# First cross attention with values in column groups and scores ahead of its jobs, and weighted sums and memory in one loop

## The chip, the core and the metric

The kernel runs on one core of a Trainium2 chip. Its engines are TensorE (PE, with its weight loads as PEld), VectorE (DVE), ScalarE (ACT) and GpSimd (POOL); SyncE (SP) issues most of the transfers. The metric is the device time of one execution in microseconds.

## What is computed

Six layers act on x, which has 32 sequences ("batches" below) of 128 tokens and 128 channels; behind each the sum is normalized over the channels. The change touches the second, the end of the third and the fourth. Cut to these:

```
# second layer: masked cross attention, 16 heads of 8 channels, 77 keys a batch
q = decoder_output @ wq_w + wq_b
k = encoder_output @ wk_w + wk_b
v = encoder_output @ wv_w + wv_b
score = jnp.einsum('bhqd,bhkd->bhqk', q, k) / jnp.sqrt(...KEY_SIZE...)
score = score * mask
score = jnp.where(score == 0, jnp.float32(NEG_INF), score)
alignment = jax.nn.softmax(score, axis=-1)
context = jnp.einsum('bhqk,bhkd->bhqd', alignment, v)
heads = context @ wo_w + wo_b
# third layer: its last step, for each token's two experts
out = out + comb[:, e:e + 1] * oe
return h + out.reshape(B, S, H)
# fourth layer: reads from a decaying memory (M: decay by distance, masked causally)
v = out32 @ W_write.T
S = jnp.einsum('bcd,bed->bce', r, w)
intra = jnp.einsum('bce,bed->bcd', S * M, vv)
return out + alpha * (reads @ W_read.T).astype(out.dtype)
```

The two other layers that matter for the order of the work are the expert tiles (third layer) before the weighted sums, and a second cross attention behind the memory.

## The kernel before

Each engine runs a program of its own, written out by hand, and waits on semaphores. The 32 batches are worked on in 8 groups (NG) of 4 (GB). x lies twice in SBUF: x_tok with tokens on the partitions, x_T with channels. The order of the stages is ret (first layer), x0 (first cross attention), dense, route and tiles (experts), mix (weighted sums), memory, x1 (second cross attention), select and experts (last layer).

**First cross attention.** A batch is two half units u of 8 heads. For one unit: TensorE makes the scores (L484) into two banks; VectorE multiplies with the mask (L544, `masked`), forms the negative (L554, `negative`) and its minimum over the keys (L561, `lowest`); GpSimd subtracts the minimum and spreads the 77 keys over three windows of 27 (L698, `shifted`); TensorE turns the windows (L495); ScalarE takes the exponential (L649). For one batch TensorE then makes the values and the sums (L511) into bank 6; for each pair of batches VectorE takes the reciprocal of the sums (L569) and multiplies (L575).

Bank 7 serves all other work one job after another: per group the projections "q" (L457) and "k" (L459), three values jobs "V0", "V1", "V2" (L464), the output projection "out" (L469) and the renewal of x_T. Each is drained by ScalarE (L623, L628, L639, L641) or, for "out", by VectorE in `add_up` (L170, then statistics L141 and L145) before the next may start. `jobs7` gives each batch a first and a second job. A values job multiplies W("x0_v") by windows of the context that stand four times side by side (tile c_rep, 128 columns a window), which SyncE loads from ctx_win, 768 KB a group (L735). TensorE's order for batch b is

```
if 0 <= 2 * b - 1 < NU:
    turn_shifted(2 * b - 1)
if first:
    job7(*first)
if b + 1 < NB:
    scores(2 * b + 2)
    scores(2 * b + 3)
if 0 <= b - 1 < NB:
    values(b - 1)
if b < NB:
    turn_shifted(2 * b)
if second:
    job7(*second)
```

GpSimd adds the output bias to the four tiles of a group at once (L720), in the group's second batch, and computes the normalization's factors (L150, L152, L705, L708) in the third batch of the next.

**Weighted sums and memory.** In `mix_*`, for each group: SyncE brings the two expert results from DRAM (L1836), ScalarE scales the first (L1865), VectorE adds both to x_tok (L170, L1846) and takes statistics, GpSimd makes the factors, ScalarE normalizes (L1873), TensorE turns the tiles and ScalarE renews x_T (L1879). `moe_left` lets all engines wait for the last renewal. Then `memory_*` prepares a mask from decay (ScalarE's exponentials and logarithm with table loads, L1350 to L1356), the product wc of two weights, tables for x1 and its factor lambda (L1057 to L1063), and runs its own loop over the groups: products of x_T with wc (L1323) and of x_T with itself one token back (L1330), the mask (L1388), the product of both (L1341), add and statistics on VectorE, normalization on VectorE (L158), turn and renewal of x_T (L1369).

## Time and profile before

| | |
|---|---|
| three runs | 1299.98 us median (1294.05 to 1306.83) |
| the profiled execution | 1302.84 us, its span 1301.0 us |
| mean granted TensorE clock | 0.838 of full speed |
| busy in the span | PE 76%, PEld 62%, DVE 56%, ACT 48%, POOL 47% |
| the chain that ended last, by engine | PE 55%, DVE 22%, POOL 8%, issue 7%, ACT 4%, DMA 2% |

Times in a trace are microseconds from the span's start. The granted clock is 1.00 at 2.4 GHz and 0.50 at 1.2 GHz. A row of the order in time gives start, duration, engine, line, operation, what it writes and reads, how many instructions were merged, and in brackets the idle time before it with what ended it. The matmul of two float32 operands is issued as two passes, so that a job of four matmuls shows as x8.

### The profile page before, as it was taken

How to read it: one execution, taken by the hardware profiler on the slowest of the kernel's cores; microseconds unless marked ns; L12 is line 12 of the kernel's file. 1: busy time of each engine (PE TensorE's matmuls, PEld its weight loads, DVE VectorE, ACT ScalarE, POOL GpSimd, SP SyncE). 2: the span in 40 equal slices, each digit the busy share in tenths (PEclk: the TensorE clock that was granted, in tenths of full speed). 3: DMA queues.
4: the chain of work that ended last, by engine and by line, in shares of the span. 5: the costliest groups of instructions: out<-in, count | busy, mean ns of one | idle time of the engine just before them, and what ended most of it. 6: DMA issues, size and time to landing. Idle time of an engine off the chain costs nothing.

```text
span 1301.0 us, 33707 instructions
## 1 busy us (share of the span) xinstructions
PE 985.5 (76%) x13132; PEld 801.1 (62%) x13132; DVE 722.3 (56%) x2048; ACT 618.3 (48%) x1269; POOL 608.5 (47%) x810
## 2 busy tenths in 40 slices
PE   8966888888758359999992679999999993137830
PEld 4435556666547149999991668888888882035510
DVE  3667597888858753333337464555555543752214
ACT  2324445555335037777767424566656651004504
POOL 0004365555534137777664444566555421007884
PEclk9977798999867569999995777999999995558965
DMA  9101110000001001111114500010100001002345
GB/s 388 60 1 45 68 51 25 26 26 2 2 1 57 9 13 50 47 46 50 45 36 129 175 8 3 10 26 10 26 26 20 20 19 32 1 2 49 42 63 168
DMA packets 53883, 61.07 MB, mean 47 GB/s; under 512 B 9681, under 2 KB 47060, under 8 KB 52320
## 3 DMA queue, kind: packets, MB, share of 16 engines
q1 hardware_dynamic: 43488, 45.79, 10.7%
q0 software_dynamic: 10240, 13.12, 5.0%
q8 instruction: 108, 1.77, 0.6%
q14 instruction: 47, 0.39, 0.1%
HBM read 42.11 MB, written 17.30 MB: 46 GB/s over the span
## 4 chain that ended last, share of the span: by engine, by line
PE 55%; DVE 22%; POOL 8%; issue 7%; ACT 4%; DMA 2%; SPq 0%; ACTq 0%; DVEq 0%; POOLq 0%
PE ps L943 7%; PE ps L1737 5%; PE ps L875 5%; PE ps L1743 5%; PE ps L1756 5%; DVE stats L141 4%; PE ps L901 3%; PE ps L877 2%; POOL x_d L698 2%; PE ps L495 2%; PE ps L511 2%; DVE x_tok_sb L170 2%; PE ps L244 2%; POOL choice_odd_sums L2219 2%; POOL rstd L152 2%
## 5 line engine op out<-in xcount | busy, mean ns | idle before, releaser
L1008 DVE TENSOR_REDUCE x_peak<-ps 128x4 f32<-128x308 f32 x256 | 110.5, 473 | 122.6 <-PE ps L877 122.4
L698 POOL TENSOR_TENSOR x_d<-x_r,x_m 128x648 f32<-128x648 f32 x64 | 105.4, 1647 | 88.2 <-DVE x_m L561 87.1
L875 PE MATMUL ps<-x_kB,x_qT 32*128 32x256 f32 x512 | 132.5, 445 | 1.4 <-issue 0.8
L901 PE MATMUL ps<-x_qT,x_kB 32*128 32x128 f32 (+1 forms) x1280 | 125.8, 317 | 0.1
L150 POOL TENSOR_SCALAR veps<-mv 128x4 f32<-128x4 f32 x64 | 20.3, 317 | 213.8 <-DVE mv L145 213.7
L1797 DVE TENSOR_TENSOR tile_h<-tile_g,ps 128x512 f32<-128x512 f32 x72 | 49.5, 688 | 118.6 <-PE ps L1743 118.6
L1129 ACT ACTIVATE x_pT<-ps 128x512 f32<-128x512 f32 x128 | 76.3, 597 | 69.2 <-PE ps L898 68.6
L649 ACT ACTIVATE x_pT<-ps 128x768 f32<-128x768 f32 x64 | 51.9, 811 | 103.5 <-PE ps L495 103.3
L901 PEld LDWEIGHTS ps<-x_qT,x_kB 32*128 32x128 f32 (+1 forms) x1280 | 97.2, 188 | 2.5 <-issue 2.4
L1824 POOL DMA_INDIRECT moe_y<-tile_y,rt_dst x72 | 73.0, 1014 | 45.6 <-issue 31.0
L1810 POOL DMA_INDIRECT tile_x<-moe_rows,rt_src x72 | 70.3, 976 | 27.4 <-issue 21.0
L877 PEld LDWEIGHTS ps<-x_kB,x_qT 32*128 32x128 f32 x512 | 79.6, 198 | 3.2
L495 PE MATMUL ps<-mats_sb,x_d 128*128 128x128 f32 x384 | 58.5, 291 | 30.3 <-POOL x_d L698 20.4
L1737 PE MATMUL ps<-tile_xT,tile_w 128*128 128x128 f32 x576 | 77.2, 277 | 1.1 <-ACT tile_xT L1765 1.1
L1743 PE MATMUL ps<-tile_xT,tile_w 128*128 128x128 f32 x576 | 76.9, 277 | 0.0
L1756 PE MATMUL ps<-expert_w,tile_h 128*128 x576 | 76.4, 275 | 0.0
L875 PEld LDWEIGHTS ps<-x_kB,x_qT 32*128 32x128 f32 x512 | 63.7, 195 | 16.0 <-issue 8.5
L898 PE MATMUL ps<-x_mT,x_less 32*128 32x128 bf16 (+1 forms) x640 | 73.5, 220 | 0.0
L166 PE MATMUL ps<-mats_sb,x_tok_sb 128*128 128x128 f32 x156 | 32.1, 341 | 53.0 <-ACT x_tok_sb L1873 29.4
L495 PEld LDWEIGHTS ps<-mats_sb,x_d 128*128 128x128 f32 x384 | 43.0, 146 | 47.0 <-POOL x_d L698 40.0
L1737 PEld LDWEIGHTS ps<-tile_xT,tile_w 128*128 128x128 f32 x576 | 70.9, 194 | 1.7 <-ACT tile_xT L1765 1.7
L1743 PEld LDWEIGHTS ps<-tile_xT,tile_w 128*128 128x128 f32 x576 | 71.0, 194 | 0.0
(363 smaller groups left out, 2698.4 us busy)
## 6 DMA issues: line engine op xcount, KB each, us to landing
x_ctx<-ctx_win SPq DMA_DIRECT2D x8, 768.0 KB, 4.5
moe_y<-moe_y SPq DMA_DIRECT2D x16, 256.0 KB, 3.4
expert_w<-w_T SPq DMA_DIRECT2D x3, 1024.0 KB, 8.8
x_T_sb<-x_T SPq DMA_DIRECT2D x2, 1024.0 KB, 8.0
x_tok_sb<-x_tok SPq DMA_DIRECT2D x1, 2048.0 KB, 14.2
expert_w<-gate_T SPq DMA_DIRECT2D x1, 2048.0 KB, 20.9
expert_w<-up_T SPq DMA_DIRECT2D x1, 2048.0 KB, 25.0
expert_w<-down_T SPq DMA_DIRECT2D x1, 2048.0 KB, 28.9
```

The costliest lines, as they stand in the source:

```text
L495: ins = e.transpose(ps[:, 4 + n, T * S:(T + 1) * S], c_d[:, u % 2, T, 4 * n:4 * n + 4, :].rearrange("p j k -> p (j k)"), ident)
L698: e.tensor_tensor(c_d[:, u % 2, :, :, 0:WIN], windows(u), c_m[:, u % 2, :].unsqueeze(1).unsqueeze(3).broadcast_to([P, 3, 8, WIN]), ALU.sub ...
L875: e.matmul(to[:, :, 0:64].rearrange("p j (t k) -> p j t k", t=2), q_g, first, start=True, stop=True)
L877: e.matmul(to[:, :, 64:SK], q_g, rest, start=True, stop=True).then_inc(A.nat_full, 1)
L898: ins = e.matmul(ps[0:rows_T, 2 + g, at * S:(at + 1) * S], keys_of(a_less, g, T), a_mT[32 * g:32 * g + 32, b % 2, :], start=False, stop=True)
L901: e.matmul(ps[0:rows_T, 2 + g, at * S:(at + 1) * S], keys_of(a_kB[:, G % 2, i, :], g, T), a_qT[32 * g:32 * g + 32, G % 2, i * S:(i + 1) * ...
L943: ins = e.matmul(ps[ch, 6, dest], xmask[rows_T, m, ch] if summing else a_V[rows_T, G % 2, v, i, ch], a_pT[rows_T, b % 2, g, T, :], start=T ...
L1008: e.tensor_reduce(a_peak[:, b % 2, g, 4 * att:4 * att + 4], ps[:, QUERY_BANKS[u % 3], 0:4 * SK].rearrange("p (j k) -> p j k", j=4), AX.X, ...
L1129: ins = e.activation(a_pT[:, b % 2, gs, T:T + 2, :], ps[:, 2 + 2 * pair:4 + 2 * pair, 0:2 * S].rearrange("p g (t q) -> p g t q", t=2), ACT ...
L1737: ins = e.matmul(ps[:, bg, k * P:(k + 1) * P], tile_w[:, j % 2, 0, k * P:(k + 1) * P], xgT[:, j % NX, :], start=True, stop=True)
L1743: ins = e.matmul(ps[:, bg + 1, k * P:(k + 1) * P], tile_w[:, j % 2, 1, k * P:(k + 1) * P], xgT[:, j % NX, :], start=True, stop=True)
L1756: ins = e.matmul(ps[:, 4 + t % 2, 0:C], hT[:, t % 2, k * P:(k + 1) * P], chunk(down_f, k, at[t]), start=k == 0, stop=k == KC - 1)
```

## The change

In the first cross attention a values job no longer reads repeated windows. It multiplies, for each batch and each of four column groups of the array, the context itself (27 keys, the stationary operand) by 32 of the channels; so 16 matmuls of 27x32 in the place of 4 of 128x128, and the tile c_rep, the input ctx_win and its loads go. The drain (L639) becomes an activation with a scale that zeroes rows counted twice. The scores stand ahead of a batch's first job; "out" moves from the third batch's first job to the second batch's second, and V1 and V2 to the third batch; `add_up` stands ahead of `masked(2 * b + 1)` instead of behind the batch; the bias is added two tiles at a time in the second and the fourth batch; at the start k comes before q, and 6 fillers are left of 16.

`mix_*` and `memory_*` become `mixed_*`, one loop in which group k's weighted sum runs beside the memory of group k - 3. The masks and wc are prepared during dense and route; x1's tables stand at the loop's start on GpSimd, its k projection and lambda in the loop. `moe_left` is gone. The weights of the last layer are loaded, and the zeros written, behind the last expert results. Two unused tiles (mem_gap, moe_gap) keep buffers of both loops apart in SBUF.

```diff
-            jobs = ((("q", G + 1), ("k", G + 1)), (("V0", G + 1), ("V1", G + 1)), (("out", G - 1), ("V2", G + 1)),
+            jobs = ((("q", G + 1), ("k", G + 1)), (("V0", G + 1), ("out", G - 1)), (("V1", G + 1), ("V2", G + 1)),
                     (("renew", G - 2), None))[i]
...
-                    if what == "V0":
-                        e.wait_ge(x0_in[G % 2], 16 * (G // 2 + 1))
+
+                    k0 = STEP * int(what[1])
+                    channels = W("x0_v").rearrange("c (g j d) -> c g j d", g=4, j=4)
                     for i in range(GB):
-                        ins = e.matmul(ps[:, 7, i * C:(i + 1) * C], c_rep[:, G % 2, i, int(what[1]), :], W("x0_v"),
-                                       start=True, stop=True)
+                        for j in range(4):
+                            ins = e.matmul(ps[32 * j:32 * j + WIN, 7, 32 * i:32 * i + 32].rearrange(
+                                "k (g d) -> k g d", g=4), ctx_T[:, G * GB + i, k0:k0 + WIN], channels[:, :, j, :],
+                                start=True, stop=True)
...
+            job7("k", 0)
             job7("q", 0)
-            job7("k", 0)
-            keep_busy(e, 3, 16)
+            keep_busy(e, 3, 6)
...
-                if first:
-                    job7(*first)
                 if b + 1 < NB:
                     scores(2 * b + 2)
                     scores(2 * b + 3)
+                if first:
+                    job7(*first)
                 if 0 <= b - 1 < NB:
                     values(b - 1)
...
+                if i == 2 and 0 <= G - 1 < NG:
+                    add_up(G - 1)
                 if b < NB:
                     masked(2 * b + 1)
                     lowest(2 * b)
                     negative(2 * b + 1)
-                if i == 2 and 0 <= G - 1 < NG:
-                    add_up(G - 1)
...
-                        ins = e.copy(dst[:, :, :, j, :], src[:, :, :, j, :])
+                        ins = e.activation(dst[:, :, :, j, :], src, ACT.Copy, scale=counted[rows_j, 8 * j:8 * j + 1])
...
-                if i == 1 and G < NG:
-                    e.tensor_tensor(x_tok[:, group(G), :], x_tok[:, group(G), :],
-                                    rows[:, 0:1, :].broadcast_to([P, GB, C]), ALU.add).then_inc(X.biased, 1)
+                if i % 2 == 1 and G < NG:
+                    two = slice(b - 1, b + 1)
+                    e.tensor_tensor(x_tok[:, two, :], x_tok[:, two, :],
+                                    rows[:, 0:1, :].broadcast_to([P, 2, C]), ALU.add).then_inc(X.biased, 1)
```

The joined loop's orders, as the new code has them for VectorE, TensorE and ScalarE:

```diff
+            for k in range(NG + 4):
+                if 0 <= k - 3 < NG:
+                    masked_products(k - 3)
+                if k < NG:
+                    weighted_sum(k)
+                if k == 0:
+                    x1_vector(e, early="sums")
+                if 0 <= k - 4 < NG:
+                    normalize(e, AT_MEM[k - 4], k - 4, x_tile(k - 4), x_tile(k - 4)).then_inc(normed, 1)
+                if 0 <= k - 3 < NG:
+                    remembered(k - 3)
+                if k == 2:
+                    x1_vector(e, early="lambda")
...
+            for k in range(NG + 5):
+                if 0 <= k - 3 < NG:
+                    outputs(k - 3)
+                if 0 <= k - 1 < NG:
+                    turn_sums(k - 1)
+                if 0 <= k - 5 < NG:
+                    turn_back(k - 5)
+                if k == 2:
+                    e.wait_ge(emptied("k", 0), empties("k", 0) + 1)
+                if 0 <= k - 1 < NG:
+                    written_and_read(k - 1)
+                if k == 1:
+                    x1_tensor(e, early=("k",))
...
+            scale(0)
+            for k in range(NG + 5):
+                if 0 <= k - 1 < NG:
+                    normalized(k - 1)
+                if k + 1 < NG:
+                    scale(k + 1)
+                if 0 <= k - 1 < NG:
+                    renew_sums(k - 1)
+                if 0 <= k - 5 < NG:
+                    renew_back(k - 5)
+                if 0 <= k - 1 < NG:
+                    written(k - 1)
+                if k == 1:
+                    x1_scalar(e, early=True)
```

TensorE in the first cross attention, before: from the q job of the first batch of a group to the first turn of the third (x_d are the shifted windows, x_pT the exponentials, x_ctx the repeated context).

```order
L457 MATMUL ps<-x_T_sb,proj_sb 128x512
L484 MATMUL ps<-x_kB,x_qT 128x308 x4
L511 MATMUL ps<-x_pT,x_V 32x128 x12
L511 MATMUL ps<-x_pT,xmask_sb 32x128 x12
L495 MATMUL ps<-mats_sb,x_d 128x128 x6
L459 MATMUL ps<-ctx_T_sb,proj_sb 128x308
L495 MATMUL ps<-mats_sb,x_d 128x128 x6
L464 MATMUL ps<-proj_sb,x_ctx 128x128 x4
L484 MATMUL ps<-x_kB,x_qT 128x308 x4
```

The same place in the changed kernel.

```order
L485 MATMUL ps<-x_kB,x_qT 128x308 x4
L455 MATMUL ps<-x_T_sb,proj_sb 128x512
L512 MATMUL ps<-x_pT,x_V 32x128 x12
L512 MATMUL ps<-x_pT,xmask_sb 32x128 x12
L496 MATMUL ps<-mats_sb,x_d 128x128 x6
L457 MATMUL ps<-ctx_T_sb,proj_sb 128x308
L496 MATMUL ps<-mats_sb,x_d 128x128 x6
L485 MATMUL ps<-x_kB,x_qT 128x308 x4
L464 MATMUL ps<-proj_sb,ctx_T_sb 27x32 x16
```

The scores (L484, now L485) stand ahead of q (L457, now L455) and of V0 (L464), while the values (L511, now L512) stand where they stood, behind both.

ScalarE behind the last expert tile in the changed kernel (moe_y are the experts' results, x_lw the terms of lambda, x_kT the first keys of x1, mem_v the memory's products).

```order
L1901 ACTIVATE moe_y<-moe_y,rt_weight 128x128 x8
L1909 ACTIVATE x_tok_sb<-x_tok_sb,fin_shift,rstd 128x128 x4
L1901 ACTIVATE moe_y<-moe_y,rt_weight 128x128 x4
L1915 COPY x_T_sb<-ps 128x512
L1922 COPY mem_v<-ps 128x512
L1102 COPY x_kT<-ps 128x308
L1170 ACT_TABLE_LOAD
L1170 ACTIVATE x_lw<-x_lw 128x2
L1909 ACTIVATE x_tok_sb<-x_tok_sb,fin_shift,rstd 128x128 x4
L1901 ACTIVATE moe_y<-moe_y,rt_weight 128x128 x4
```

The scale of group 2 (third row) stands behind the normalization of group 0 (second row), and the exponential for lambda behind the copies of mem_v and x_kT.

VectorE at the same place in the changed kernel (x_neg_lam and x_sub_w are x1's factors, mem_s the masked products).

```order
L145 BN_AGGR mv<-stats 128x2 x4
L1065 TENSOR_SCALAR x_lw<-x_lw 128x1
L1066 TENSOR_TENSOR x_neg_lam<-x_lw 128x1
L1067 TENSOR_SCALAR x_sub_w<-cols_sb 128x1
L1809 TENSOR_TENSOR mem_s<-ps,mem_mask 128x512
L170 SCALAR_TENSOR_TENSOR x_tok_sb<-x_tok_sb,moe_y 128x512
L1798 SCALAR_TENSOR_TENSOR x_tok_sb<-moe_y,rt_weight,x_tok_sb 128x128 x4
```

Lambda (L1065, L1066) stands between the third group's statistics and the fourth group's weighted sum; before it stood in the preparation, behind all eight.

## Rows read from the trace of the kernel before

**Rows 1.** Busy time by stretch; columns: stretch, length, PE, PEld, DVE, ACT, POOL, PEclk, DMA.

```profile
124.80:374.50 249.70, 201.13 (x2508) 145.72 (x2508) 193.82 (x299) 118.48 (x252) 131.14 (x104) 0.89 0.10 32
684.50:765.00 80.50, 41.65 (x332) 35.36 (x332) 55.46 (x229) 43.13 (x105) 41.11 (x73) 0.69 0.41 123
```

**Rows 2.** The same view: a low stretch, and one group at full clock.

```profile
190.70:199.90 9.20, 8.21 (x68) 5.43 (x66) 5.52 (x8) 3.51 (x7) 4.84 (x3) 0.50 0.03 11
...
231.90:258.80 26.90, 21.79 (x312) 16.42 (x312) 24.08 (x38) 14.80 (x33) 16.15 (x14) 1.00 0.10 31
```

**Rows 3.** VectorE's order in time in the first cross attention, rows with idle.

```profile
146.03 0.80 DVE L544 TENSOR_TENSOR x_t<-ps,x_mask 128x616 f32<-128x616 f32 x1 [7.37 <-PE ps L484]
...
201.20 0.80 DVE L544 TENSOR_TENSOR x_t<-ps,x_mask 128x616 f32<-128x616 f32 x1 [4.98 <-PE ps L484]
...
228.96 0.80 DVE L544 TENSOR_TENSOR x_t<-ps,x_mask 128x616 f32<-128x616 f32 x1 [2.46 <-PE ps L484]
...
241.56 0.69 DVE L170 SCALAR_TENSOR_TENSOR x_tok_sb<-x_tok_sb,ps 128x512 f32<-128x512 f32 x1 [1.16 <-PE ps L469]
...
255.84 0.80 DVE L544 TENSOR_TENSOR x_t<-ps,x_mask 128x616 f32<-128x616 f32 x1 [1.59 <-PE ps L484]
```

**Rows 4.** Order in time of all engines, weighted sums.

```profile
689.52 0.69 DVE L170 SCALAR_TENSOR_TENSOR x_tok_sb<-x_tok_sb,moe_y 128x512 f32<-128x512 f32 x1 [8.14 <-ACT moe_y L1865]
...
691.06 1.28 ACT L1865 ACTIVATE moe_y<-moe_y,rt_weight 128x128 f32<-128x128 f32 x4 [1.58 <-DMA moe_y<-moe_y]
...
692.62 0.66 DVE L170 SCALAR_TENSOR_TENSOR x_tok_sb<-x_tok_sb,moe_y 128x512 f32<-128x512 f32 x1
...
695.29 1.65 ACT L1873 ACTIVATE x_tok_sb<-x_tok_sb,fin_shift,rstd 128x128 f32<-128x128 f32 x4 [1.14 <-POOL fin_shift L1896]
```

**Rows 5.** The same view, preparation and memory.

```profile
720.01 1.28 ACT L1350 ACT_TABLE_LOAD   x1
...
728.94 2.05 PE L1323 MATMUL ps<-mem_wc,x_T_sb 128*128 128x128 f32 x8 [7.07 <-issue]
...
748.15 0.68 DVE L1388 TENSOR_TENSOR mem_s<-ps,mem_mask 128x512 f32<-128x512 f32 x1
...
751.67 0.68 DVE L1388 TENSOR_TENSOR mem_s<-ps,mem_mask 128x512 f32<-128x512 f32 x1
```

**Rows 6.** The same view, start of the first cross attention.

```profile
127.71 1.40 PE L459 MATMUL ps<-ctx_T_sb,proj_sb 128*128 128x308 f32 x2 [0.83 <-ACT x_qT L623]
...
128.90 5.18 PE L137 MATMUL ps<-filler 128*128 128x512 f16 x16
...
129.14 2.11 ACT L628 ACTIVATE x_kB<-ps,x_kbias,picks_sb 128x308 f32<-128x308 f32 x4 [1.49 <-PE ps L459]
...
134.74 1.16 PE L464 MATMUL ps<-proj_sb,x_ctx 128*128 128x128 f32 x8
...
139.36 2.07 PE L464 MATMUL ps<-proj_sb,x_ctx 128*128 128x128 f32 x8 [1.15 <-ACT x_V L639]
...
142.58 2.08 PE L457 MATMUL ps<-x_T_sb,proj_sb 128*128 128x512 f32 x2 [1.15 <-ACT x_V L639]
```

**Rows 7.** The same view, TensorE in the second cross attention: column groups.

```profile
794.97 0.46 PE L844 MATMUL ps<-proj_sb,ctx_T_sb 128*32 128x32 f32 x32
```

**Rows 8.** The same view, one group of the first cross attention.

```profile
232.12 1.60 DVE L554 SCALAR_TENSOR_TENSOR x_r<-x_t 128x616 f32<-128x616 f32 x1
...
235.38 0.79 DVE L554 SCALAR_TENSOR_TENSOR x_r<-x_t 128x616 f32<-128x616 f32 x1
...
243.65 0.23 POOL L150 TENSOR_SCALAR veps<-mv 128x4 f32<-128x4 f32 x1 [2.11 <-DVE mv L145]
...
245.47 0.20 POOL L708 TENSOR_TENSOR x_shift<-x_shift,rstd 128x4 f32<-128x4 f32 x1
...
254.05 1.02 PE L457 MATMUL ps<-x_T_sb,proj_sb 128*128 128x512 f32 x2
...
257.32 1.76 DVE L569 RECIPROCAL x_over<-ps 128x256 f32<-128x256 f32 x1
```

306 lines of the change are left out of this document (148 added, 158 removed).

## The prediction

> **What bounds the kernel now.** I read busy time by stretch first, then VectorE's order in time with its waits, then the order of all engines where the diff touches. The first cross attention takes 249.7 us, VectorE busy 193.8 and TensorE 201.1 of them; the weighted sums, the preparation of the memory and the memory itself take 80.5 us, 684.5 to 765.0, up to the second cross attention [rows 1]. All else is only carried along by the change.
>
> In the cross attention one group of four batches takes 26.9 us at full clock, VectorE busy for 24.08 [rows 2]. Its order in time shows where it is idle: 7.37 us at the start, then in every group once before L544 (1.59 us, or 2.46, or 4.98) and once before L170 (1.16) [rows 3]. Over the seven inner groups the first kind is 16.25 us (4 x 1.59, 2.46, 2.45, 4.98: 5.1 of it lie above 1.59) and the second 8.8. So VectorE is the bound, with a loop latency beside it, and TensorE's low clock lengthens that loop: from 190.7 to 199.9 the granted clock is 0.50, that is 1.2 instead of 2.4 GHz, and the 4.98 us wait ends right behind [rows 2, 3].
>
> In the second place VectorE does the weighted sums without a pause, 3.10 us a group (689.52 to 692.62) [rows 4], then stands for the preparation, then does the memory without a pause, 3.52 us a group (748.15 to 751.67) [rows 5].
>
> **The first cross attention: the start.** Before, the first values job starts at 134.74. Now k (1.40) is projected first, its drain takes 2.11, then q (2.08 at low clock), then 6 fillers instead of 16 (5.18; I take 2.6 for six, since they run before the clock rises), then scores: the values jobs start near 133.9, 0.9 us earlier. They had 1.16, 1.16 and, at low clock, 2.07 us of matmuls, each followed by the drain [rows 6]. The second attention has the column-group form: 32 passes in 0.46 us [rows 7]. I take 0.4 to 0.7, with an unchanged drain (the same 128 elements a partition): 0.7 + 0.7 + 1.6 = 3.0 saved. Scores(2) and (3) no longer wait behind q(1), 2.08 us [rows 6]. Sum **-6.0**. It goes through, because the chain behind is unchanged. Bounds: -5 (low clock, ten fillers fewer) to -7.2.
>
> **The steady groups.** Follow the second batch of a group, whose first L544 is at 255.84 [rows 3]. TensorE did the turn, then q at 254.05, then scores, then values, and VectorE its L544, its reduce, and the reciprocal L569 at 257.32, right when the values are ready [rows 8]. With scores ahead of q, L544 comes 0.95 us earlier, near 254.9. But the values still come after turn, scores and q, so the reciprocal stays at 257.3 and the 0.95 us reappears there as a wait. **The stall moves from L544 to L569 and gains nothing.** What gains is L554 behind it: 1.60 us there, while GpSimd's bias add is running, and 0.79 elsewhere [rows 8]. Half a bias add, begun while VectorE waits, ends before it: -0.8. The Trainium skill (SBUF — State Buffer, reading of the diagram) says that a GpSimd operation and a VectorE one with two SBUF inputs lock each other out for a whole instruction; by that rule the other half, now in the fourth batch, could give back up to 0.6, and the group would gain 0.2.
>
> The output projection moves from the third batch's first job to the second's second. It still needs bank 7 drained of V0, and V0 waits for the k drain of 2.1 us. I get its start 1.9 us after the third batch's L544, and L170 1.3 us behind. VectorE now asks for it after three operations of 0.7 instead of six, at 2.1 us: it waits about 1.0 instead of 1.16, so -0.15. Against it stands GpSimd: its four small normalization operations (243.65 to 245.67 [rows 8]) now come right behind the second shift of the third batch and delay the next shift; that chain is about 0.25 us longer than VectorE's work. Sum -0.7 a group, seven groups: **-4.9**. The shorter matmuls of the values jobs (24 x 0.7 us of TensorE) gain nothing here: they lie beside GpSimd's shifts. The loads of context windows that go were waited for by nobody.
>
> TensorE, however, gets longer gaps, and the clock fell in a thin stretch before. I add 0.87 us (2.46 - 1.59) in two more groups: **+1.5**. Attention in all: **-9.4**.
>
> The Trainium skill (TensorEngine Tiling, Key Properties) states that changing the tiling mode drains TensorE, and 24 values jobs switch twice each. The second attention's row shows its 32 passes without such a gap [rows 7]; by that row it costs nothing.
>
> **Sums and memory in one loop.** The masks and table loads move into the routing, where ScalarE and VectorE wait for others; cost nothing, and 1.28 us a table load if that cover failed [rows 5]. VectorE keeps its work: 8 x 3.10 + 8 x 3.52 + 1.5 of small ones = 54.5, so from 689.52 a loop without waits would finish at 744. It cannot. ScalarE now does normalized(0), 1.65 us from 695.29, ahead of scale(2), 1.28 [rows 4]: 698.3, and VectorE waits 1.6. Then lambda: ScalarE first renews x_T (698.9), waits for the memory product at low clock (2.05 [rows 5]) and copies it (701.6), waits for the second product and the k projection (1.7 + 1.2), copies (704.4), loads the table: 705.9. VectorE reached that wait at 701.4 and stands 4.6; behind it are masked(0) and weighted_sum(3), for which TensorE and ScalarE wait in turn. Then scale(3) (1.6 more, behind normalized(1)), then outputs(0) behind the second pair of products at low clock (3.4). The first memory group ends at 717.4. After it one step of 7.5 us, three of 3.10 + 3.52 = 6.65, three of 3.5, the last normalization 1.6, turn and copy 1.8: 758.8, against the 765.0 of [rows 1]: -6.2. In a 6.65 us step TensorE has 4.3 us of work at full clock and 8.4 at low, so it will be low in part: +0.7. **-5.5**, bounds +1.5 (low clock through four steps) and -11 (lambda and scales on time). Weights and zeros, 5 MB, are issued near 712; at the 123 GB/s of [rows 1] they take 41 us, to 753, in time by little.
>
> **Sum.** -9.4 - 5.5 = -14.9 against 1302.84, the profiled execution's own time, gives 1287.9. That execution is 2.86 us above the median of 1299.98, so I predict 1285.
>
> **The rivals.**
> *Scores were the limit.* If the values come in time after all, the waits before L544 go (16.25) and those before L170 (8.8), with the start (6) and two thirds of the loop's stalls (8): 39 us, 1261. For it: VectorE has no wait before L569 in an undisturbed group now. Against: it is 0.05 us from one.
> *The joined loop gives nothing.* Its first four steps stall 6 us more than worked out; each stall is a hand-over in a chain of ten. Then 1291.
> *The low clock: slower than before.* If each inner group has a fall like that of 190.7 to 199.9, it costs 7 x 3.39 (4.98 - 1.59) = 23.7 where 5.1 are paid now, +18.6, and four joined steps last 8.4 instead of 6.65, +7.0. With -6.0 - 4.9 - 6.2 that is +8.5: 1308. It decides from five of the seven groups on. For it: TensorE loses 17 us of work and ten fillers. Against: the group of 231.9 to 258.8 kept its clock with TensorE busy for 21.79 of 26.90 [rows 2]. The Trainium skill (TensorE: Matmul & The Clock Gate, the HAM clock gate) says that the throttled state is the default and activity releases it; that rule points to this rival, whose time is 1308.
> *The attention gains only at its start.* -0.7 a group is a difference of larger terms; this lies in my forecast's own range.
>
> **How the numbers follow.** Forecast 0.46 (1279 to 1291), scores 0.18, loop gives nothing 0.18, low clock 0.18. The range takes in most of the outer two: 1270 to 1303. A measurement tells about 1% (13 us) from no change. Faster, below 1287: 0.65 of the first case, all of the second, a little of the others, 0.51. Slower by over 1% needs more than the low clock's 1308: 0.07. The rest 0.42.
>
> **What would show it.** Right: the second batch's first L544 near 140; in inner groups about 1 us of wait before L569 and 0.6 before the second batch's L544; a wait near 1 before L170; a period of 26.2 at full clock; 4 to 5 us of VectorE wait before the two lambda operations; the joined loop over 74 to 76 us after it starts. Wrong: periods near 25 (scores were the limit), a granted clock of the attention under 0.85 (0.89 now), or joined steps over 7.5 us.

## The result and the profile after

| | before | changed |
|---|---|---|
| first measurement, 19 runs each | 1299.98 us median (1288.87 to 1307.21) | 1292.89 us (1287.97 to 1299.98), ratio 0.9953, interval 0.9935 to 0.9971 |
| second measurement | 1300.08 us | 1292.01 us, ratio 0.9930, interval 0.9904 to 0.9955 |
| the profiled execution | 1302.84 us, span 1301.0 | 1290.12 us, span 1288.3 |
| mean granted clock | 0.838 | 0.850 |

The change gives 7 to 8 us (medians 7.1 and 8.1 apart), where 15 were forecast. The two profiled executions lie 12.7 us apart: that of before is 2.9 above its median, that of the changed kernel 2.8 below. So I compare stage by stage, over several traces. Line numbers of the changed kernel are a little higher: L545 masks, L555 is the negative, L562 the minimum, L570 the reciprocal, L485, L512 and L496 are scores, values and turns, L644 drains a values job. Four marks cut a trace: VectorE's first instruction of the attention, its last L170 there, the first transfer of the experts' results and the first q projection of the second attention. Order in time, before:

```profile
124.79 0.15 DVE L586 TENSOR_SCALAR x_qbias<-cols_sb 128x1 f32<-128x1 f32 x1 [1.82 <-ACT x_T_sb L392]
...
371.98 0.69 DVE L170 SCALAR_TENSOR_TENSOR x_tok_sb<-x_tok_sb,ps 128x512 f32<-128x512 f32 x1 [2.29 <-PE ps L469]
...
684.46 5.04 SPq L1836 DMA_DIRECT2D moe_y<-moe_y  x8
...
765.06 2.04 PE L835 MATMUL ps<-x_T_sb,proj_sb 128*128 128x512 f32 x2 [0.72 <-ACT x_T_sb L1369]
```

The same marks, changed kernel.

```profile
124.11 0.15 DVE L587 TENSOR_SCALAR x_qbias<-cols_sb 128x1 f32<-128x1 f32 x1 [1.82 <-ACT x_T_sb L392]
...
363.02 0.69 DVE L170 SCALAR_TENSOR_TENSOR x_tok_sb<-x_tok_sb,ps 128x512 f32<-128x512 f32 x1 [2.27 <-PE ps L470]
...
676.60 6.02 SPq L1782 DMA_DIRECT2D moe_y<-moe_y  x8
...
754.08 1.55 PE L836 MATMUL ps<-x_T_sb,proj_sb 128*128 128x512 f32 x2 [0.72 <-ACT x_T_sb L1926]
```

Differences of such marks in the profiled execution of each kernel (the experiments follow below), and their time against before:

| kernel | attention | dense to tiles | sums and memory | behind | ratio, interval |
|---|---|---|---|---|---|
| before | 247.19 | 312.48 | 80.60 | 535.94 | 1 |
| changed | 238.91 | 313.58 | 77.48 | 534.22 | 0.9953, 0.9935 to 0.9971 |
| changed_again | 239.65 | 313.85 | 77.62 | 534.74 | 0.9930, 0.9904 to 0.9955 |
| att_alone | 239.66 | 313.19 | 80.66 | 539.00 | 0.9966, 0.9945 to 0.9986 |
| loop_alone | 247.09 | 312.74 | 76.13 | 533.58 | 0.9948, 0.9928 to 0.9967 |
| bias_whole | 240.59 | 314.01 | 77.67 | 534.71 | 0.9954, 0.9934 to 0.9974 |
| job_first | 251.71 | 314.00 | 77.42 | 535.18 | 1.0014, 0.9992 to 1.0036 |
| scores_split | 239.46 | 313.68 | 79.57 | 536.77 | 0.9944, 0.9911 to 0.9978 |
| fillers | 244.27 | 312.62 | 78.37 | 534.99 | 0.9971, 0.9953 to 0.9990 |
| fillers_three | 236.35 | 313.12 | 76.89 | 532.66 | 0.9894, 0.9865 to 0.9923 |
| loop_tail | 240.31 | 313.61 | 76.72 | 529.73 | 0.9896, 0.9859 to 0.9932 |
| loop_start | 240.75 | 313.48 | 77.61 | 535.04 | 0.9943, 0.9917 to 0.9968 |
| loop_pipe | 238.88 | 314.01 | 69.60 | 530.02 | 0.9856, 0.9822 to 0.9889 |
| loop_pipe_tail | 239.00 | 313.59 | 68.41 | 532.02 | 0.9840, 0.9806 to 0.9875 |
| values_first | 259.05 | 313.68 | 77.51 | 537.42 | 1.0054, 1.0031 to 1.0077 |
| pipe_busy_end | 240.31 | 313.62 | 72.34 | 533.33 | 0.9894, 0.9865 to 0.9923 |
| best | 239.58 | 313.17 | 71.88 | 535.21 | 0.9861, 0.9827 to 0.9894 |
| pipe_tail_fill | 238.93 | 312.60 | 66.90 | 533.68 | 0.9864, 0.9817 to 0.9911 |
| pipe_fill | 237.02 | 314.00 | 70.04 | 533.42 | 0.9878, 0.9826 to 0.9931 |

The attention gains 7 to 8 us, the loop 3; the stage between them takes 0.7 to 1.5 us more in every trace that has the new attention without fillers.

**The attention.** VectorE's order in time, changed kernel: the start, then one group (rows of before: [rows 3]).

```profile
139.71 0.80 DVE L545 TENSOR_TENSOR x_t<-ps,x_mask 128x616 f32<-128x616 f32 x1 [2.20 <-PE ps L485]
...
245.83 0.80 DVE L545 TENSOR_TENSOR x_t<-ps,x_mask 128x616 f32<-128x616 f32 x1 [0.72 <-PE ps L485]
...
248.36 1.76 DVE L570 RECIPROCAL x_over<-ps 128x256 f32<-128x256 f32 x1 [1.03 <-PE ps L512]
...
256.30 0.69 DVE L170 SCALAR_TENSOR_TENSOR x_tok_sb<-x_tok_sb,ps 128x512 f32<-128x512 f32 x1 [0.97 <-PE ps L470]
...
263.10 1.76 DVE L570 RECIPROCAL x_over<-ps 128x256 f32<-128x256 f32 x1 [1.28 <-PE ps L512]
...
272.96 0.80 DVE L545 TENSOR_TENSOR x_t<-ps,x_mask 128x616 f32<-128x616 f32 x1 [0.73 <-PE ps L485]
```

The first three waits are those that I had named. The fourth, 1.28 us in the fourth batch, is new, and TensorE's order in time shows its cause: the same values and sums take 0.86 and 0.84 us in one batch, 1.49 and 1.51 in the other.

```profile
246.78 0.86 PE L512 MATMUL ps<-x_pT,x_V 128*32 128x128 f32 x24
...
247.46 0.84 PE L512 MATMUL ps<-x_pT,xmask_sb 128*32 128x128 f32 x24
...
260.26 1.49 PE L512 MATMUL ps<-x_pT,x_V 128*32 128x128 f32 x24
...
261.52 1.51 PE L512 MATMUL ps<-x_pT,xmask_sb 128*32 128x128 f32 x24
```

Busy time by stretch, changed kernel (columns as in [rows 1]): the group has a mean clock of 0.94, four microseconds of it 0.57, mostly at 1.2 GHz.

```profile
245.10:272.20 27.10, 23.25 (x388) 16.08 (x388) 23.02 (x38) 16.25 (x34) 16.80 (x15) 0.94 0.01 2
259.50:263.50 4.00, 4.00 (x89) 3.13 (x86) 2.72 (x5) 1.44 (x4) 3.32 (x5) 0.57 0.01 4
```

The two late products make 1.30 us (1.49 + 1.51 - 0.86 - 0.84), just the wait. Five inner groups in a row have this wait, 1.38 three times, then 1.28 and 1.21 (181.50 to 290.15). It is not what the low clock costs a group in all: the trace of changed_again, the same kernel once more, holds a group at full clock, without the fourth wait but with a new one before the next group's first mask. Busy time by stretch, changed_again, from one group's second batch to the next's:

```profile
164.29:190.64 26.35, 20.55 (x381) 14.33 (x381) 23.20 (x37) 15.32 (x32) 16.93 (x15) 1.00 0.01 2
```

VectorE's order in time, changed_again:

```profile
185.58 0.80 DVE L545 TENSOR_TENSOR x_t<-ps,x_mask 128x616 f32<-128x616 f32 x1 [0.35 <-PE ps L485]
```

So a group takes 26.35 us at full clock and 27.13 to 27.34 with the low stretch over those values: a fall costs 0.8 to 1.0 us there, not 1.3. The sixth group's fall lies later, and that group takes 28.26 us. Changed kernel:

```profile
300.10:328.36 28.26, 22.59 (x384) 15.76 (x384) 23.19 (x37) 16.19 (x33) 16.78 (x15) 0.94 0.01 2
```

**The joined loop.** VectorE's order in time, changed kernel.

```profile
681.73 0.69 DVE L170 SCALAR_TENSOR_TENSOR x_tok_sb<-x_tok_sb,moe_y 128x512 f32<-128x512 f32 x1 [8.17 <-ACT moe_y L1901]
...
690.11 0.69 DVE L170 SCALAR_TENSOR_TENSOR x_tok_sb<-x_tok_sb,moe_y 128x512 f32<-128x512 f32 x1 [1.35 <-ACT moe_y L1901]
...
697.63 0.15 DVE L1065 TENSOR_SCALAR x_lw<-x_lw 128x1 f32<-128x1 f32 x1 [4.33 <-ACT x_lw L1170]
...
700.34 0.69 DVE L170 SCALAR_TENSOR_TENSOR x_tok_sb<-x_tok_sb,moe_y 128x512 f32<-128x512 f32 x1 [1.45 <-ACT moe_y L1901]
...
706.57 0.69 DVE L170 SCALAR_TENSOR_TENSOR x_tok_sb<-x_tok_sb,ps 128x512 f32<-128x512 f32 x1 [3.04 <-PE ps L1872]
```

Those four waits I had worked out as 1.6, 4.6, 1.6 and 3.4. The loop's last steps, changed kernel, VectorE with GpSimd:

```profile
740.45 0.66 DVE L1809 TENSOR_TENSOR mem_s<-ps,mem_mask 128x512 f32<-128x512 f32 x1
...
740.93 1.04 POOL L152 TENSOR_TENSOR rstd<-veps,minus_half 128x4 f32<-128x4 f32 x1
...
741.96 0.94 POOL L1201 TENSOR_SCALAR x_kB<-x_kT,picks_sb 128x256 f32<-128x256 f32 x1
742.00 1.29 DVE L158 TENSOR_SCALAR x_tok_sb<-x_tok_sb,mv,rstd 128x128 f32<-128x128 f32 x4 [0.89 <-POOL rstd L152]
```

A normalization (L158) stands behind one operation of 0.66 us, while GpSimd needs about 1.4 for its factors (740.62 to 741.97), and then runs beside GpSimd's key table: 1.29 us instead of the 1.08 of the earlier steps. Three such steps take 4.68 us each.

### The profile page after: what moved, and what is told of

It reads as the page before. It is cut to its first block, busy times and chain, and to the rows that moved or that the text cites. A ratio compares the mean times of both kernels' runs of the same rounds, so it can differ in the third digit from the quotient of the medians.

```text
span 1288.3 us, 34850 instructions
## 1 busy us (share of the span) xinstructions
PE 976.3 (76%) x13698; PEld 788.0 (61%) x13698; DVE 716.9 (56%) x2048; ACT 629.5 (49%) x1269; POOL 611.2 (47%) x818
## 3 DMA queue, kind: packets, MB, share of 16 engines
q8 instruction: 112, 1.84, 0.6%
## 4 chain that ended last, share of the span: by engine, by line
PE 56%; DVE 21%; POOL 8%; issue 7%; ACT 5%; DMA 2%; SPq 0%; DVEq 0%; ACTq 0%; POOLq 0%
PE ps L944 7%; PE ps L876 5%; PE ps L1668 5%; PE ps L1674 5%; PE ps L1687 5%; DVE stats L141 4%; PE ps L512 3%; PE ps L902 3%; PE ps L878 2%; DVE x_tok_sb L170 2%; PE ps L244 2%; POOL choice_odd_sums L2280 2%; POOL rstd L152 2%; DVE mv L145 1%; POOL choice_sums L2280 1%
## 5 line engine op out<-in xcount | busy, mean ns | idle before, releaser
L150 POOL TENSOR_SCALAR veps<-mv 128x4 f32<-128x4 f32 x64 | 17.6, 276 | 200.2 <-DVE mv L145 194.6
L496 PE MATMUL ps<-mats_sb,x_d 128*128 128x128 f32 x384 | 57.4, 287 | 27.7 <-POOL x_d L703 18.9
L1687 PEld LDWEIGHTS ps<-expert_w,tile_h 128*128 128x128 f32 x576 | 70.0, 192 | 0.3 <-issue 0.2
L496 PEld LDWEIGHTS ps<-mats_sb,x_d 128*128 128x128 f32 x384 | 42.5, 145 | 44.3 <-POOL x_d L703 29.4
```

The lines of the kernel that those rows point to most:

```text
L496: ins = e.transpose(ps[:, 4 + n, T * S:(T + 1) * S], c_d[:, u % 2, T, 4 * n:4 * n + 4, :].rearrange("p j k -> p (j k)"), ident)
L1687: ins = e.matmul(ps[:, 4 + t % 2, 0:C], hT[:, t % 2, k * P:(k + 1) * P], chunk(down_f, k, at[t]), start=k == 0, stop=k == KC - 1)
```

## The experiments

All are made from the changed kernel, except for the two parts.

**The two parts alone, and the whole again.** att_alone is the kernel before with the attention's edits, loop_alone with the joined loop, changed_again the change itself.

> The kernel before with the edits of the first cross attention alone; weighted sums and memory stay apart. From the two traces: the start gained 6.2 us and the groups behind it 2.1, of 8.3 in all. Theory (both halves of the change gain, the attention the most): 7 to 8 us faster than before, ratio near 0.994, VectorE's waits in an inner group 0.7, 1.0, 1.0 and 1.3 as in the changed kernel. Rival (the profiled runs flatter the attention, since that of before held a low stretch that most runs do not have): 3 to 5 us faster, ratio 0.996 to 0.998.

> The kernel before with the joined loop alone; the first cross attention stays as it was. From the two traces: the loop gained 3.1 us from its first transfer to the second cross attention's q projection, instead of the 5.5 forecast. Theory: 3 us faster than before, ratio 0.9975, and in the profile three steps of 4.7 us at the loop's end with a VectorE wait of 0.9 before each normalization. Rival (what the loop gains the later stages give back): ratio 1.000 within 0.15%.

> The changed kernel itself again, to stand beside its parts (attention alone 0.9966, loop alone 0.9948). Theory (the parts add up): ratio 0.990 to 0.992. Rival (they do not, as the first measurement of 0.9953 says): 0.994 to 0.997.

Measured: 0.9966, 0.9948 and 0.9930. The attention alone gives 4.4 us, nearer to its rival, of the 9.4 that I had. In its trace the attention is 7.5 us shorter, but 0.7 is lost in the stage behind it and 3.1 behind the memory, where the granted clock is 0.50 from 757 to 794.5 us (before: from 763.5 to 794). The loop alone gives 6.8, more than twice the 3 of its theory, where its own stage shows 4.5; its rival falls. The product of the parts is 0.9914; the whole's two intervals reach from 0.9904 to 0.9971, so whether the parts add up is not decided.

**The bias in one piece.**

```diff
-                if i % 2 == 1 and G < NG:
-                    two = slice(b - 1, b + 1)
+                if i == 1 and G < NG:
...
+                                    rows[:, 0:1, :].broadcast_to([P, GB, C]), ALU.add).then_inc(X.biased, 1)
```

> The changed kernel with the bias again added to four tiles at once in the second batch of a group. The prediction put 0.8 us a group on the halves. Theory: VectorE's L555 behind the reciprocal takes 1.6 us again, VectorE's busy time rises by 0.8 to 0.9 a group and so does the period: 5 to 6 us slower than the changed kernel, ratio near that of before (0.999). Rival (that time lies in the wait that follows, 1.0 us before L170 or 1.3 before L570): period up by less than 0.3, 0 to 2 us slower.

Measured 0.9954, 1293.52 us against 1292.01 and 1292.89: no difference, so the theory falls. Order in time, bias_whole:

```profile
250.34 1.76 DVE L570 RECIPROCAL x_over<-ps 128x256 f32<-128x256 f32 x1 [1.04 <-PE ps L512]
...
250.64 1.26 POOL L725 TENSOR_TENSOR x_tok_sb<-x_tok_sb,rows_sb 128x512 f32<-128x512 f32 x1
...
252.01 0.74 DVE L555 SCALAR_TENSOR_TENSOR x_r<-x_t 128x616 f32<-128x616 f32 x1
```

Since VectorE waits ahead of the reciprocal, even the whole addition (250.64 to 251.90) now lies beside it, and L555 behind it takes 0.74 us, not the 1.60 of [rows 8]. It is the moved stall that took GpSimd out of the way, not the halves.

**The job ahead of the scores again.**

```diff
+                if first:
+                    job7(*first)
                 if b + 1 < NB:
                     scores(2 * b + 2)
                     scores(2 * b + 3)
-                if first:
-                    job7(*first)
```

> The changed kernel with one edit of the attention undone: a batch's first job again ahead of its scores on TensorE. The prediction said of this edit that the stall only moves from the masks (L545) to the reciprocal (L570) and gains nothing. Theory (that holds): the waits before L545 grow by 0.9 and those before L570 in the second batch shrink by as much, period within 0.3 of 27.15, time within 2 us of the changed kernel. Rival (scores ahead were what gained): period 0.8 to 1.1 longer, 6 us slower.

Measured 1.0014; the median lies 11 to 12 us above the changed kernel's, 8 to 11 by the ratios: the rival holds, and more. Order in time, job_first:

```profile
273.54 1.54 PE L496 MATMUL ps<-mats_sb,x_d 128*128 128x128 f32 x6 [2.62 <-POOL x_d L703]
...
274.88 1.06 PE L166 MATMUL ps<-mats_sb,x_tok_sb 128*128 128x128 f32 x4
...
275.87 1.41 PE L485 MATMUL ps<-x_kB,x_qT 32*128 32x308 f32 x8
...
277.31 0.80 DVE L545 TENSOR_TENSOR x_t<-ps,x_mask 128x616 f32<-128x616 f32 x1 [2.48 <-PE ps L485]
```

From the second batch's wait to L170 the two orders cost the same: 0.72 + 10.47 us (245.83 to 256.30) against 1.59 + 9.75 (254.62 to 264.37, job_first). That is the place that I had looked at. The loss is in TensorE's work of the fourth batch, where the job is the renewal of x_T: its turn stands between GpSimd's late shift and the scores, at low clock. Busy time by stretch, 150 to 345 us, before:

```profile
150.00:345.00 195.00, 162.42 (x2197) 120.83 (x2199) 167.63 (x252) 100.11 (x216) 112.53 (x89) 0.94 0.07 22
```

The same in the changed kernel:

```profile
150.00:345.00 195.00, 162.81 (x2707) 113.59 (x2708) 163.90 (x263) 108.99 (x211) 117.05 (x96) 0.94 0.01 2
```

And in job_first:

```profile
150.00:345.00 195.00, 150.17 (x2616) 107.46 (x2605) 159.38 (x246) 104.17 (x207) 113.83 (x93) 0.91 0.01 2
```

The granted clock is 0.94 before and after, and 0.91 in job_first. How much of its loss is order and how much the clock, these rows don't separate. The kernel before has this order too, and its groups take 26.9 to 27.8 us and one 30.3, where those of job_first take 28.3 to 30.4: the other edits of the attention, without the scores ahead, make the groups longer.

**Fillers against the low clock.** fillers has the second piece alone, fillers_three all three.

```diff
+                if b % GB == 0 and first and b:
+                    e.wait_ge(X.free7, USE7[first])
+                    keep_busy(e, 7, 4)
...
                     scores(2 * b + 2)
+                    if b % GB == 2 and first and b > GB:
+                        e.wait_ge(X.free7, USE7[first])
+                        keep_busy(e, 7, 4)
                     scores(2 * b + 3)
...
                 if second:
+                    if b % GB == 2:
+                        e.wait_ge(X.free7, USE7[second])
+                        keep_busy(e, 7, 3)
                     job7(*second)
```

> The changed kernel with four filler matmuls (128x512) on TensorE in bank 7 between the two scores of each third batch, in the place of the 0.9 us that TensorE idles there. Theory (the low clock behind that idle stretch makes the values of the batch late): the granted clock stays at 1.00 in the inner groups, VectorE's wait of 1.3 us before L570 in the fourth batch falls to 0.1, the period goes from 27.15 to 25.9, and the kernel is 7 to 9 us faster than the changed one. Rival (the wait is made by the longer drain and by GpSimd's four small operations ahead of the shift, and the low clock only goes with it): the clock stays up but the wait stays above 0.8 and the period above 26.7. Second rival (the clock falls somewhere else in the group): period unchanged, the wait before another operation.

> The changed kernel with filler matmuls (128x512) at three idle places of a group on TensorE, all in bank 7 while it is free: four ahead of the group's first turn, four between the third batch's two scores, three ahead of V2. One place alone only moved the low stretch to 19.5 us behind the group's start. Theory (what the clock takes is the missing gain of the attention): no fall in the inner groups, no wait above 1.1 us in them, a period of 25.9, and the kernel 7 to 9 us faster than the changed one. Rival (fillers cost as much as the clock: each delays the turn or the scores behind it): no fall, but the waits before L545 grow, period 27, within 2 us. Second rival: the falls stay.

With one place the falls move, as the second rival had it (the clock stays at 0.94, and one fall lies from 240 to 244), but they cost more where they land: the attention takes 244.27 us, and the median is 4 to 5 us above the changed kernel's. VectorE's order in time, fillers:

```profile
241.68 0.80 DVE L548 TENSOR_TENSOR x_t<-ps,x_mask 128x616 f32<-128x616 f32 x1 [0.96 <-PE ps L485]
...
248.00 0.80 DVE L548 TENSOR_TENSOR x_t<-ps,x_mask 128x616 f32<-128x616 f32 x1 [1.99 <-PE ps L485]
```

fillers_three, busy time by stretch:

```profile
150.00:345.00 195.00, 167.52 (x2781) 112.20 (x2781) 167.13 (x266) 108.83 (x211) 120.10 (x100) 0.98 0.01 2
```

With three places the clock is 0.98, and the ratio of 0.9894 puts the kernel 5 to 8 us below the changed one. VectorE's order in time, fillers_three (L554 masks):

```profile
271.29 0.80 DVE L554 TENSOR_TENSOR x_t<-ps,x_mask 128x616 f32<-128x616 f32 x1 [1.08 <-PE ps L485]
...
292.57 0.80 DVE L554 TENSOR_TENSOR x_t<-ps,x_mask 128x616 f32<-128x616 f32 x1 [0.35 <-PE ps L485]
...
297.98 0.80 DVE L554 TENSOR_TENSOR x_t<-ps,x_mask 128x616 f32<-128x616 f32 x1 [1.08 <-PE ps L485]
```

The wait of 1.3 us before the reciprocal in the fourth batch is gone and the group takes 26.69 us, 0.34 more than the group at full clock of changed_again: its wait before the second batch's mask is 1.08 instead of 0.73. A group of fillers_three in which the clock still falls takes 28.27 us (216.32 to 244.59). So the fall is a cost of its own, and the fillers, which delay what stands behind them, give a part back. The gain of the whole is not shown to come from there: the attention is 2.6 to 3.3 us shorter than in the two traces of the changed kernel, only 1.3 to 1.7 of it in six groups, and other stages are shorter too. The Trainium skill (TensorE: Matmul & The Clock Gate, the HAM clock gate) says that activity releases the throttle; the step from 0.94 to 0.98 agrees, while the fillers in one place left it at 0.94.

**Two other orders on TensorE.** values_first puts a batch's first job behind the values:

```diff
-                if first:
-                    job7(*first)
                 if 0 <= b - 1 < NB:
                     values(b - 1)
+                if first:
+                    job7(*first)
```

scores_split puts the first of the two scores ahead of the turn:

```diff
+                if b + 1 < NB:
+                    scores(2 * b + 2)
                 if 0 <= 2 * b - 1 < NU:
                     turn_shifted(2 * b - 1)
                 if b + 1 < NB:
-                    scores(2 * b + 2)
                     scores(2 * b + 3)
```

> The changed kernel with a batch's first job behind its values on TensorE (turn, scores, values, job, turn, job). Theory (VectorE's 1.04 us wait before L570 in the second batch is the q projection of 1.12 us standing ahead of the values): that wait goes, the period falls from 27.15 to 26.1 and the kernel is 5 to 7 us faster. Rival (q, then its drain, then k and its drain of 2.1 are the chain behind the output projection, so the time moves to L170): the wait before L170 grows from 0.96 to about 2, period within 0.3 of 27.15.

> The changed kernel with the first of a batch's two scores moved ahead of the turn of the last half unit on TensorE (scores, turn, scores, job, values, turn, job). Theory (VectorE's 0.72 wait before L545 in the second batch is that turn, and the other waits are measured from it): that wait goes, period 26.4 to 26.7, 3 to 5 us faster. Rival (turn and exponential come 0.4 us later, and the values with them): the wait before L570 grows from 1.04 to 1.4 or more, period within 0.3 of 27.15, within 2 us.

values_first: 1.0054 (1.0031 to 1.0077), 15 us slower. The rival's wait grows by twice what it said, and the groups, which were to stay within 0.3 us, take 28.9 to 31.2. Order in time, values_first:

```profile
258.80 2.11 ACT L631 ACTIVATE x_kB<-ps,x_kbias,picks_sb 128x308 f32<-128x308 f32 x4
260.79 0.82 ACT L654 ACTIVATE x_pT<-ps 128x768 f32<-128x768 f32 x1
...
265.06 1.16 PE L470 MATMUL ps<-proj_sb,x_cT 128*128 128x128 f32 x8 [0.80 <-ACT x_V L644]
...
266.33 0.69 DVE L170 SCALAR_TENSOR_TENSOR x_tok_sb<-x_tok_sb,ps 128x512 f32<-128x512 f32 x1 [3.15 <-PE ps L470]
```

A later q makes k later, k's drain of 2.11 us then holds the exponential behind it on ScalarE, and the chain of bank 7 (q, k, V0, out) ends in a wait of 3.15 us instead of 0.97. scores_split: 0.9944, no difference; the wait before the mask went, and the one before the reciprocal grew from 1.04 to 1.84, so its rival holds. VectorE's order in time, scores_split:

```profile
277.54 1.76 DVE L571 RECIPROCAL x_over<-ps 128x256 f32<-128x256 f32 x1 [1.84 <-PE ps L512]
```

**The joined loop's start.** loop_start takes the scales ahead and lambda late, on ScalarE and VectorE:

```diff
             scale(0)
+            scale(1)
             for k in range(NG + 5):
+                if k + 2 < NG:
+                    scale(k + 2)
                 if 0 <= k - 1 < NG:
                     normalized(k - 1)
-                if k + 1 < NG:
-                    scale(k + 1)
...
+                if k == 4:
+                    x1_scalar(e, early="lambda")
...
-                if k == 2:
+                if k == NG:
                     x1_vector(e, early="lambda")
```

loop_pipe is loop_start with the hand-overs reordered, on TensorE and ScalarE:

```diff
-                if 0 <= k - 3 < NG:
+                if 0 < k - 3 < NG:
                     outputs(k - 3)
                 if 0 <= k - 1 < NG:
                     turn_sums(k - 1)
+                if k == 2:
+                    outputs(0)
...
+                if k == 2:
+                    x1_scalar(e, early="k")
+                if 0 <= k - 2 < NG:
+                    written(k - 2)
                 if 0 <= k - 1 < NG:
                     renew_sums(k - 1)
                 if 0 <= k - 5 < NG:
                     renew_back(k - 5)
-                if 0 <= k - 1 < NG:
-                    written(k - 1)
-                if k == 1:
-                    x1_scalar(e, early="k")
```

> The changed kernel with the scales one group further ahead of the normalizations on ScalarE, the exponential of lambda three steps later on ScalarE and the two lambda operations behind the last weighted sum on VectorE. Theory (the four start waits of 1.35, 4.33, 1.45 and 3.04 us are a matter of order): the first three go; the wait for outputs(0) stays at 2 to 3; the first memory sum comes 6 to 7 us earlier, and the kernel is 5 to 7 us faster. Rival (VectorE then reaches the masked products before TensorE at low clock has made them, so that the time comes back as a wait there): the first memory sum comes under 3 us earlier.

> The kernel with the scales ahead and lambda late (whose first memory sum stayed 24.8 us behind the first weighted sum), and besides: on ScalarE the copy of the memory product (L1922) one step later, so that normalized(1) does not wait for it, the copy of the keys behind normalized(1), and on TensorE outputs(0) ahead of the products of group 1. Theory (what holds the loop's start is the order in which ScalarE and TensorE take the hand-overs of one group after another, not VectorE): the first memory sum comes 17 to 20 us behind the first weighted sum instead of 24.8, and the kernel is 5 to 7 us faster than the changed one. Rival (TensorE at low clock is the limit there: turn 1.1, products 2.1 and 1.9, outputs 1.9 a group): 23 us or more, gain under 2 us.

loop_start, order in time: three waits went, and their time came back in two, 3.56 and 7.34 us (10.9 in all, where 10.2 stood).

```profile
697.22 0.69 DVE L1811 TENSOR_TENSOR mem_s<-ps,mem_mask 128x512 f32<-128x512 f32 x1 [3.56 <-PE ps L1863]
...
708.35 0.69 DVE L170 SCALAR_TENSOR_TENSOR x_tok_sb<-x_tok_sb,ps 128x512 f32<-128x512 f32 x1 [7.34 <-PE ps L1874]
```

The first memory sum stays 24.8 us behind the first weighted sum (24.84 in the changed kernel), the time does not change. loop_pipe, order in time:

```profile
697.57 1.13 PE L1874 MATMUL ps<-mem_v,mem_s 128*128 128x128 f32 x8 [0.60 <-ACT mem_v L1926]
...
699.20 0.65 DVE L170 SCALAR_TENSOR_TENSOR x_tok_sb<-x_tok_sb,ps 128x512 f32<-128x512 f32 x1
```

Here it comes after 17.3 us (from 681.92), with no wait right before it (one of 3.47 before the first mask is left), and the kernel takes 1283.27 us, 0.9856. The theory holds: what bounded the start was the order in which ScalarE and TensorE take up one group's hand-overs behind another's, not VectorE; the low clock alone, which the rival named, did not keep it at 23 us.

**The joined loop's end.** loop_tail is the changed kernel with this order on VectorE, loop_pipe_tail is loop_pipe with it:

```diff
-                if 0 <= k - 3 < NG:
+                if 3 <= k < NG:
                     masked_products(k - 3)
...
-                if 0 <= k - 4 < NG:
+                if k == NG:
+                    masked_products(k - 3)
+                if 4 <= k < NG:
                     normalize(e, AT_MEM[k - 4], k - 4, x_tile(k - 4), x_tile(k - 4)).then_inc(normed, 1)
+                if NG <= k < NG + 2:
+                    masked_products(k - 2)
                 if 0 <= k - 3 < NG:
                     remembered(k - 3)
+                if k >= NG:
+                    normalize(e, AT_MEM[k - 4], k - 4, x_tile(k - 4), x_tile(k - 4)).then_inc(normed, 1)
```

> The changed kernel with another order of VectorE's last four steps of the joined loop: the mask of the next group first, the memory's sum, then the normalization of the group before, so that between a group's statistics and its normalization stands the sum of the next. Theory (three steps of 4.7 us in the place of the 3.5 that I predicted, because the normalization waits 0.9 for GpSimd's factors and runs beside GpSimd's key tables): the waits of 0.90, 0.89 and 0.90 go, the last steps take 3.5 to 3.9, the second attention's q projection comes 2.5 to 3.5 us earlier behind the loop's start, and the kernel is 3 us faster than the changed one. Rival (ScalarE's and TensorE's share of a group is the limit there): steps stay at 4.4 or more, gain under 1 us.

> The former with the other order of VectorE's last steps as well. Theory (start and end of the joined loop are apart, so gains add): 9 to 11 us faster than the changed kernel, ratio to before near 0.986. Rival (a part of the 4.3 us that the new end gained was the clock rising 13 us earlier in the second attention, which depends on how TensorE was busy just before): 5 to 7 us faster, with the low stretch of the second attention as long as in the changed kernel.

loop_tail: 0.9896, medians 4.3 us below changed_again (the intervals overlap); but the loop's stage gains only 0.9, as the rival had it. The three normalizations take 1.08 us again, without a wait, but VectorE now waits for TensorE, 0.65, 1.40 and 0.20 us, and then x1's value jobs hold the last turns back. Five microseconds lie behind the loop, where the second attention's low stretch is shorter in this one execution. How long it can be shows in the busy time by stretch, changed kernel:

```profile
754.50:782.00 27.50, 25.53 (x237) 20.06 (x237) 8.83 (x20) 6.71 (x15) 8.30 (x18) 0.50 0.04 10
```

And loop_pipe, at the same place of its program:

```profile
751.00:761.50 10.50, 9.96 (x98) 8.53 (x96) 3.85 (x10) 2.42 (x6) 3.51 (x8) 0.51 0.01 2
```

loop_pipe_tail: 1281.51 us, 0.9840, 10.5 us below changed_again, within the theory's 9 to 11. It is 1.8 us below loop_pipe, where the end alone gave 4.3, and its low stretch is 24 us long (from 738), as the rival had it; with intervals that overlap, whether the gains add is not decided.

**Fillers at the loop's end, and all together.** pipe_busy_end adds fillers in bank 6 to the last four steps of loop_pipe; best has those of fillers_three as well; pipe_tail_fill and pipe_fill join the attention's fillers to loop_pipe_tail and loop_pipe.

> The kernel with the hand-overs of the joined loop reordered (loop_pipe), with eight filler matmuls on TensorE in each of the loop's last four steps, in the free bank 6. Theory (the second attention begins slowly because TensorE was thin before it): its low stretch, 10 us in loop_pipe and 28 in the changed kernel, goes, and the kernel is 2 to 4 us faster than loop_pipe (ratio to before near 0.983). Rival (that stretch comes from the chain of single steps with which the second attention begins, whatever was before): the low stretch stays at 10 us or more, same time as loop_pipe within 1 us.

> Both together with the reordered loop: fillers at three places of an attention group, the reordered joined loop, fillers at its end. If the parts add up: 8 to 10 us from the attention, 9 from the loop and 2 to 4 from its end below the changed kernel, near 1272 us, ratio 0.978. If the fillers of the attention bring nothing: near 1280, ratio 0.984.

> The changed kernel with the fillers at three places of an attention group, the reordered start of the joined loop and the reordered end; no fillers in the loop. If the gains add up (6 and 10.5 us below the changed kernel's 1292): 1275 to 1277, ratio to before 0.981. If they do not: as loop_pipe_tail, 1281, ratio 0.984 to 0.986.

> The same without the reordered end of the loop. If the gains add up: 1276 to 1279, ratio 0.982. If they do not: as loop_pipe, 1283, ratio 0.985 to 0.987.

pipe_busy_end: 1286.94 us (0.9894), 2.7 us longer in the loop, and the second attention's clock still low for 21 us: the rival holds. best: 1283.18 us (0.9861). pipe_tail_fill: 1280.89 (0.9864, 0.9817 to 0.9911); pipe_fill: 1281.06 (0.9878, 0.9826 to 0.9931). Five kernels end between 1280.9 and 1283.3; their medians are 8 us or more below the changed kernel's, and the attention's fillers add nothing measurable to the reordered loop. Their traces show why the groups give nothing: with the same fillers the clock falls in three of six inner groups (in best, pipe_fill and pipe_tail_fill), where it falls in two in fillers_three. Groups with a fall take 27.7 to 28.3 us, those without one 26.35 to 26.71, and six take 164.2 to 164.4 us, as long as in the changed kernel (164.2). Why the falls come back is open.

## Why the prediction was wrong

- **The start, -6.0.** The second batch's first mask stands at 139.71, 5.6 us nearer to the attention's first instruction than before, the third's (146.61) 22.50 us behind it instead of 28.69: -6.2. The sum is right, partly by luck. "An unchanged drain" was wrong: a values job's drain takes 1.48 us (L644) instead of 1.06, and two stand in this chain. Against that the second batch's scores no longer wait for the third drain (1.15 before), which I had not counted.
- **Where the stall goes.** Waits of 0.6, 1 and 1.0 were named, 0.72, 1.03 and 0.97 stand there. Right at that place. "Gains nothing" fails for the edit as a whole: undone in the changed kernel, it costs 12 us of the attention, most of it in the fourth batch, which I had not followed.
- **"Half a bias add": -0.8.** L555 takes 0.74 us as forecast, but in bias_whole too: right size, wrong cause. By the rule of the Trainium skill (SBUF — State Buffer, reading of the diagram) the other half could have given back 0.6. In the trace VectorE's L555 at 264.77 starts first and takes 0.78 us, and GpSimd's addition at 264.85 takes 1.29 instead of 0.73: the later one pays, as the rule says, and here it is not VectorE. In the full-clock group of changed_again GpSimd's addition starts first (183.85), and L555 (184.25) takes 0.99 instead of 0.79.
- **The period, 26.2 at full clock.** It is 26.35 (changed_again), against 26.88 before: an undisturbed group gained 0.5 where I had 0.7. VectorE's busy time fell by 0.9 (24.08 to 23.20), and its waits grew by about as much as the new 0.35 before the next group's first mask, where I had 0.25 for GpSimd's delay; 0.73 + 1.04 stand where I had 0.6 + 1.0. The last group with the end gained nothing (34.7 us from 328.36, and from 337.34 before). So "-0.7, seven groups: -4.9" was six of 0.53, -3.2.
- **"Low clock: +1.5".** Two groups more of 0.87 are 1.7, not 1.5. Six groups take 164.2 us (164.14 to 328.36) and 164.6 in changed_again, against 166.4 before. Over six undisturbed ones the low clock costs 6.1 and 6.5 us, where before paid 5.1: +1.0 and +1.4. The size was about right, but not the picture: not two groups more but nearly every one holds a fall, most of them of 3.5 us. The attention gained 8.3 us in this trace, 6.4 to 8.3 in the others that have it unchanged, not 9.4.
- **Behind the attention, 0.** The stage between takes 0.7 to 1.5 us more in the traces that have the new attention without fillers, and 0.3 more in loop_alone, which has the preparation there: a loss that I had not, whose cause is open.
- **The joined loop, -5.5: its last term failed.** The start waits were right within 0.4, and so were the steps (four of 6.82, for 7.5 and three of 6.65, which should have been 6.62). "Three of 3.5" were three of 4.68: +3.5, the largest miss of the prediction. The last normalization waits 1.47 us, and with its turn and copy takes 4.3 for 3.4. I took the last steps' busy time for their length and did not ask what stands between a group's statistics and its normalization. The start was 1.1 us shorter than worked out, and the 0.7 for the low clock did not come on top, so the stage takes 77.5 us, where 74 to 76 were the sign of being right. It gained 3.1. That these steps are long by VectorE's order alone is not shown: with the other order (loop_tail) the stage gained only 0.9.
- **The sum.** -8.3, +1.1 and -3.1 make -10.3, where -14.9 stood; in changed_again, whose profiled execution lies at its median, -7.5, +1.4 and -3.0 make -9.2. The medians give 7.1 and 8.1 (before's own trace lies 2.9 above its median), and the two measurements' intervals reach from 3.8 to 12.5 us. So three terms failed together: the loop's last steps, the groups' gain, and the stage between that was put at nothing.
- **The rivals.** "Scores were the limit" fell (the waits stayed), as did "the joined loop gives nothing" (loop_alone). "Low clock, slower" had a mechanism that is there, at under a tenth of its price (1.0 to 1.4 of 18.6), and no joined step took its 8.4 us. "The attention gains only at its start" is near: the start gave 6.2 us of the 7.5 to 8.3 that the changed kernel's two traces show.

## What to carry to other kernels

Where an in-order engine serves several groups, work out which group's hand-over stands in front of the next one's, on each engine; taking waits off the engine that shows them (loop_start) gained nothing; reordering the two that feed it as well (loop_pipe) gained 9 us. Follow an edit of a loop's body through every kind of iteration, not only the one where the wait shows. In the last steps of a pipeline cover is gone: count latencies there, not busy time. Before a cost is worked out by subtraction, look for the undisturbed case in another trace of the same kernel: the wait at low clock was 1.3 us, what it cost a group 0.8 to 1.0.
